# Attention steps: query and key bias as a three-row product, output product from rounded parts

**Trace summary.** One profiled execution on the slowest core, in us unless ns is written; L12 is line 12 of the kernel. 1 busy time (PEld: TensorE's weight loads), 2 busy tenths in 40 slices (PEclk: granted clock), 3 DMA queues, 4 the chain that ended last, 5 costly groups with the idle time before them and its releaser, 6 DMA issues.

```text
span 351.8 us, 9223 instructions
## 1 busy us (share of the span) xinstructions
PE 258.4 (73%) x3413; PEld 213.5 (61%) x3429; DVE 245.3 (70%) x677; ACT 156.1 (44%) x356; POOL 206.0 (59%) x191
## 2 busy tenths in 40 slices
PE   1867938865999999998630112399999989989890
PEld 0655826744676766766410001289999988989890
DVE  3896583598898999999667777544855949557340
ACT  2185816231454544534207600335856836647350
POOL 4749463542565756755201650435889898898743
PEclk9998985986899999999855555569999999999997
DMA  8991000260010000001029530114274675746122
GB/s 252 375 383 65 1 0 0 95 268 2 17 34 21 29 16 15 32 19 34 17 49 329 190 119 2 30 31 151 31 271 77 225 178 148 268 61 193 16 34 30
DMA packets 24737, 36.09 MB, mean 103 GB/s; under 512 B 1920, under 2 KB 19328, under 8 KB 24576
## 3 DMA queue, kind: packets, MB, share of 16 engines
q1 hardware_dynamic: 21632, 31.45, 26.0%
q0 software_dynamic: 3072, 4.20, 7.1%
HBM read 29.35 MB, written 6.29 MB: 101 GB/s over the span
## 4 chain that ended last, share of the span: by engine, by line
DVE 39%; PE 36%; issue 12%; POOL 4%; ACT 3%; DMA 2%; DVEq 1%; SPq 1%; POOLq 0%; ACTq 0%
PE bank L1623 11%; PE bank L1615 8%; DVE CTX L1176 4%; DVE X L1061 3%; PE bank L1357 3%; DVE CTX L1297 3%; PE bank L1449 3%; DVE X L1040 2%; POOL W2l L611 2%; DVE mx L1046 2%; DVE X L1050 2%; PE bank L1488 2%; DVE X L1036 2%; ACT X L738 2%; PE bank L1367 2%
## 5 line engine op out<-in xcount | busy, mean ns | idle before, releaser
L611 POOL TENSOR_TENSOR W2l<-V,W2h 128x1024 fp32r<-128x1024 f32 x16 | 42.1, 2631 | 0.0
L571 POOL TENSOR_TENSOR X<-X,cf 128x512 f32<-128x512 f32 x16 | 16.6, 1040 | 41.5 <-DVE X L1040 37.5
L1623 PE MATMUL bank<-W2h,rounded 128*128 128x256 f32 x128 | 37.0, 289 | 3.5 <-POOL W2l L611 3.5
L1615 PE MATMUL bank<-XETf,CTX 128*128 128x256 f32 x128 | 39.3, 389 | 0.1
L1615 PE MATMUL bank<-rounded,W1h 128*128 128x256 f32 x128 | 38.4, 382 | 0.0
L641 POOL DMA_INDIRECT out<-CTX,IDX x16 | 28.5, 1780 | 14.3 <-DVE CTX L1297 12.2
L1623 PE MATMUL bank<-W2h,HMl 128*128 128x256 f32 x128 | 35.8, 280 | 0.0
L1623 PE MATMUL bank<-W2l,rounded 128*128 128x256 f32 x128 | 35.7, 279 | 0.0
L1449 PE MATMUL bank<-rounded,XTh 128*128 128x512 f32 (+1 forms) x128 | 32.3, 378 | 0.8 <-issue 0.8
L1488 PE MATMUL bank<-w_o,AT 128*128 128x264 f32 x64 | 24.8, 482 | 10.7 <-DVE X L1065 4.4
L807 ACT ACTIVATE bank<-bank,cols 128x256 f32<-128x256 f32 x64 | 26.0, 444 | 14.9 <-PE bank L1615 12.5
(11 more groups left out here) (211 smaller groups left out, 722.1 us busy)
## 6 DMA issues: line engine op xcount, KB each, us to landing
CTX<-in_w SPq DMA_DIRECT2D x16, 512.0 KB, 6.8
V<-in_w SPq DMA_DIRECT2D x8, 1024.0 KB, 5.8
CTX<-in_ctx SPq DMA_DIRECT2D x4, 1024.0 KB, 11.8
X<-in_x SPq DMA_DIRECT2D x4, 512.0 KB, 6.4
out<-RES SPq DMA_DIRECT2D x16, 128.0 KB, 1.7
normed_rows<-RES SPq DMA_DIRECT2D x4, 512.0 KB, 2.9
CTX<-in_b SPq DMA_DIRECT2D x1, 1024.0 KB, 9.4
V<-in_w_qkv SPq DMA_DIRECT2D x1, 768.0 KB, 13.6
```

The source lines that it names most:

```text
L611: nc.gpsimd.tensor_tensor(W2l[:, f, :], W2[:, j, f, :], W2h[:, f, :].bitcast(F32), ALU.subtract).then_inc(w2l_ready, 1)
L1615: last = nc.tensor.matmul(bank[f // 2][:, (f % 2) * CAP:(f % 2 + 1) * CAP], w[:, f * P:(f + 1) * P], x, start=k == 0, stop=k == len(passes ...
L1623: last = nc.tensor.matmul(bank[4 + h][:, 0:D], x[:, f, h * P:(h + 1) * P], w[:, f, :], start=f == 0 and k == 0, stop=f == FC - 1 and k == ...
```

**Timings so far.**

- median of 3 runs: 354.45 us (353.82 to 354.52)
- profiled execution, its own time: 353.67 us
- span of the profiled execution: 351.8 us
- TensorE matmul busy: 258.4 us, 73%
- VectorE busy: 245.3 us, 70%
- ScalarE busy: 156.1 us, 44%
- GpSimd busy: 206.0 us, 59%
- chain that ended last: DVE 39%, PE 36%, issue 12%, POOL 4%, ACT 3%

**Computes.**

```python
def _L0_attn_ref(x, norm_w, Wq, bq, Wk, bk, Wv, bv, Wo, bo):
    xn = x * jax.lax.rsqrt(jnp.mean(x * x, axis=-1, keepdims=True) + EPS) * norm_w
    q = (xn @ Wq.T + bq).reshape(B, T, H, hd).transpose(0, 2, 1, 3)
    k = (xn @ Wk.T + bk).reshape(B, T, H, hd).transpose(0, 2, 1, 3)
    v = (xn @ Wv.T + bv).reshape(B, T, H, hd).transpose(0, 2, 1, 3)
    scores = jnp.einsum('bhqd,bhkd->bhqk', q, k) * scale
    scores = jnp.where(causal, -jnp.inf, scores)
    attn = jax.nn.softmax(scores, axis=-1)
    out = jnp.einsum('bhqk,bhkd->bhqd', attn, v)
    out = out.transpose(0, 2, 1, 3).reshape(B, T, D)
    out = out @ Wo.T + bo
    return xn + out
```

**Modification.** The query and key bias no longer is an addition on VectorE. It is written as three bf16 rows, which sum to the fp32 bias, and TensorE adds them into bank 2 as the first product of each tile; VectorE transposes straight out of the bank. The three bf16 rows are made once, on GpSimd, ahead of the context's gains. For tiles 0 to 13 the output product is made as three products of rounded parts: ScalarE rounds the values (ATh), GpSimd subtracts to get the rest (ATl), and the weights are split once before the steps. Tiles 14 and 15 keep the plain fp32 product. GpSimd's steps are put in another order, so that the first operation of the residual lies between the sum and the subtraction.

```diff
-        QK, QKT0, KE, SC, ST, QKT1 = (X[:, t:t + n, :].rearrange("p t d -> p (t d)")
-                                      for t, n in ((0, 2), (2, 2), (4, 2), (8, 2), (10, 2), (12, 2)))
+        QKT0, KE, SC, ST, QKT1 = (X[:, t:t + n, :].rearrange("p t d -> p (t d)")
+                                      for t, n in ((2, 2), (4, 2), (8, 2), (10, 2), (12, 2)))
...
+        ATh = sb("ATh", [P, DC, P], F32R)
+        ATl = sb("ATl", [P, DC, P], F32R)
+        wh_o = sb("wh_o", [P, DC, D + NE], F32R)
+        wl_o = sb("wl_o", [P, DC, D + NE], F32R)
+        bqk_parts = sb("bqk_parts", [P, 2 * D], BF16)
+        bqk_left = sb("bqk_left", [P, 2 * D])
...
-            first_rows, other_rows = slice(0, row_at["g_init"][1]), slice(row_at["g_init"][1], NROW)
+            first_rows, other_rows = slice(0, row_at["bqk"][1]), slice(row_at["bqk"][1], NROW)
...
+            def rows_in_three(b, b_parts, b_left, step_done, parts_done):
+
                 mid, low = slice(2 * S, P), slice(3 * S, P)
-                nc.gpsimd.tensor_copy(b_in_parts[:, :], b).then_inc(b_in_step, 1)
-                pool.wait_ge(b_in_step, 1)
-                nc.gpsimd.tensor_tensor(b_in_left[:, :], b, b_in_parts[:, :], ALU.subtract).then_inc(b_in_step, 1)
-                pool.wait_ge(b_in_step, 2)
-                nc.gpsimd.tensor_copy(b_in_parts[mid, :], b_in_left[mid, :]).then_inc(b_in_step, 1)
-                pool.wait_ge(b_in_step, 3)
-                nc.gpsimd.tensor_tensor(b_in_left[low, :], b_in_left[low, :], b_in_parts[low, :], ALU.subtract).then_inc(b_in_step, 1)
-                pool.wait_ge(b_in_step, 4)
-                nc.gpsimd.tensor_copy(b_in_parts[low, :], b_in_left[low, :]).then_inc(b_in_ready, 1)
-                pool.wait_ge(b_in_ready, 1)
+                nc.gpsimd.tensor_copy(b_parts[:, :], b).then_inc(step_done, 1)
+                pool.wait_ge(step_done, 1)
...
-            b_in_rows()
+            rows_in_three(row("b_in"), b_in_parts, b_in_left, b_in_step, b_in_ready)
+            rows_in_three(row("bqk"), bqk_parts, bqk_left, bqk_step, bqk_ready)
...
-            def residual(t, j):
+            def residual_start(t, j):
 
                 pool.wait_ge(xa_ready, t + 1)
                 nc.gpsimd.tensor_tensor(XW[:, :], XA[:, j, :], row("norm_w"), ALU.mult).then_inc(xw_step, 1)
+
+            def residual(t, j, started=False):
+
+                if not started:
+                    residual_start(t, j)
...
+            pool.wait_ge(woh_ready, 1)
+            nc.gpsimd.tensor_tensor(wl_o[:, :, :], w_o[:, :, :], wh_o[:, :, :].bitcast(F32), ALU.subtract).then_inc(wol_ready, 1)
+
+            def values_left(t):
+
+                pool.wait_ge(ath_ready, t + 1)
+                if later(t, 1):
+                    pool.wait_ge(o_done, t)
+                nc.gpsimd.tensor_tensor(ATl[:, :, :], AT[:, :, :], ATh[:, :, :].bitcast(F32), ALU.subtract).then_inc(atl_ready, 1)
 
             def values_out(t):
 
                 pool.wait_ge(parts_ready, t + 1)
                 if later(t, 1):
+                    pool.wait_ge(atl_ready, min(t, WHOLE_FROM) if isinstance(t, int) else t)
+                if isinstance(t, int) and t > WHOLE_FROM:
                     pool.wait_ge(o_done, t)
                 nc.gpsimd.tensor_tensor(AT[:, :, :].rearrange("p c q -> p (c q)"), head_parts[:, 0, :], head_parts[:, 1, :], ALU.add).then_inc(at_ready, 1)
 
             def step(n, j):
                 if live(n - 3) and not (isinstance(n, int) and n == NT + 2):
                     values_out(n - 3)
+                if live(n + 1):
+                    residual_start(n + 1, (j + 1) % 2)
+                if live(n - 3) and not whole(n - 3):
+                    values_left(n - 3)
                 if live(n):
                     spread(n, j)
                 if live(n + 1):
-                    residual(n + 1, (j + 1) % 2)
+                    residual(n + 1, (j + 1) % 2, True)
 
             attention_steps(pool, step)
 
@@ -757,11 +794,23 @@
             normed(1, 1)
...
+            act.wait_ge(wo_ext_ready, 1)
+            nc.scalar.activation(wh_o[:, :, :], w_o[:, :, :], ACT.Copy).then_inc(woh_ready, 1)
             act.wait_ge(wl_ready, DC)
+
+            def values_rounded(t):
+
+                act.wait_ge(at_ready, t + 1)
+                if later(t, 1):
+                    act.wait_ge(o_done, t)
+                    act.wait_ge(atl_ready, t)
+                nc.scalar.activation(ATh[:, :, :], AT[:, :, :], ACT.Copy).then_inc(ath_ready, 1)
 
             def step(n, j):
                 if live(n - 3):
                     outputs(n - 3)
+                    if not whole(n - 3):
+                        values_rounded(n - 3)
                 if live(n):
...
-                nc.vector.tensor_tensor(QK[:, :], bank[2][:, :], row("bqk"), ALU.add).then_inc(qk_ready, 1)
                 if later(t, 2):
                     dve.wait_ge(s_done, t - 1)
-                dve.wait_ge(qk_ready, t + 1)
-                nc.vector.transpose(QKT[j % 2][:, :, :, :].rearrange("p a b c -> p (a b c)"), QK[:, :]).then_inc(qkt_ready, 1)
+                nc.vector.transpose(QKT[j % 2][:, :, :, :].rearrange("p a b c -> p (a b c)"), bank[2][:, :]).then_inc(qkt_ready, 1)
...
             def qkv(t):
+                if later(t, 1):
+                    pe.wait_ge(qkt_ready, t)
+                else:
+                    pe.wait_ge(bqk_ready, 1)
+                nc.tensor.matmul(bank[2][:, :], bf16c("rows_of_three"), bqk_parts[:, :], start=True, stop=False)
                 pe.wait_ge(xt_ready, t + 1)
                 if later(t, 1):
-                    pe.wait_ge(qk_ready, t)
                     pe.wait_ge(v_ready, t)
                 else:
                     pe.wait_ge(router_split, 2)
@@ -1446,7 +1497,7 @@
                     for k, (x, w, c) in enumerate(passes):
                         if k == 2 * DC:
                             pe.wait_ge(xtl_ready, t + 1)
-                        last = nc.tensor.matmul(to, x[:, c, :], w[:, c, part], start=k == 0, stop=k == len(passes) - 1)
+                        last = nc.tensor.matmul(to, x[:, c, :], w[:, c, part], start=k == 0 and part.start > 0, stop=k == len(passes) - 1)
                 last.then_inc(qkv_done, 1)
...
-            def output(t, c):
+            def output(t, half):
+
+                if whole(t):
+                    output_whole(t, half)
+                    return
+                if half == 0:
+                    pe.wait_ge(ath_ready, t + 1)
+                    if later(t, 1):
+                        pe.wait_ge(x2_ready, t)
+                    else:
+                        pe.wait_ge(wol_ready, 1)
+                passes = [(x, w, c) for x, w in ((ATh, wh_o), (ATh, wl_o), (ATl, wh_o)) for c in range(DC)]
+                for k in range(3 * half, 3 * half + 3):
+                    x, w, c = passes[k]
+                    if k == 2 * DC:
+                        pe.wait_ge(atl_ready, t + 1)
+                    last = nc.tensor.matmul(bank[7][:, 0:D + NE], x[:, c, :], w[:, c, :], start=k == 0, stop=k == len(passes) - 1)
+                if half:
+                    last.then_inc(o_done, 1)
+
+            def output_whole(t, c):
                 if c == 0:
```

More of the change, by code:

```diff
@@ L311, in perceiver @@
         qkv_done = sem("qkv_done")
-        qk_ready = sem("qk_ready")
+        bqk_step = sem("bqk_step")
+        bqk_ready = sem("bqk_ready")
+        woh_ready = sem("woh_ready")
+        wol_ready = sem("wol_ready")
+        ath_ready = sem("ath_ready")
+        atl_ready = sem("atl_ready")
         qkt_ready = sem("qkt_ready")
@@ L422, in live, with whole @@
             return not isinstance(t, int) or 0 <= t < NT
+        WHOLE_FROM = NT - 2
+        def whole(t):
+            return isinstance(t, int) and t >= WHOLE_FROM
         def indices_of(e):
@@ L504, in blocks @@
                                         f32c("own").rearrange("p (b s) -> p b s", b=BT), ALU.mult).then_inc(gt_ready, 1)
-            def b_in_rows():
-                b = row("b_in")
+            def rows_in_three(b, b_parts, b_left, step_done, parts_done):
                 mid, low = slice(2 * S, P), slice(3 * S, P)
-                nc.gpsimd.tensor_copy(b_in_parts[:, :], b).then_inc(b_in_step, 1)
-                pool.wait_ge(b_in_step, 1)
-                nc.gpsimd.tensor_tensor(b_in_left[:, :], b, b_in_parts[:, :], ALU.subtract).then_inc(b_in_step, 1)
-                pool.wait_ge(b_in_step, 2)
-                nc.gpsimd.tensor_copy(b_in_parts[mid, :], b_in_left[mid, :]).then_inc(b_in_step, 1)
-                pool.wait_ge(b_in_step, 3)
-                nc.gpsimd.tensor_tensor(b_in_left[low, :], b_in_left[low, :], b_in_parts[low, :], ALU.subtract).then_inc(b_in_step, 1)
-                pool.wait_ge(b_in_step, 4)
-                nc.gpsimd.tensor_copy(b_in_parts[low, :], b_in_left[low, :]).then_inc(b_in_ready, 1)
-                pool.wait_ge(b_in_ready, 1)
+                nc.gpsimd.tensor_copy(b_parts[:, :], b).then_inc(step_done, 1)
```

(9 more changed lines are left out.)

**After the run.** Change in run time: -0.78%.

The changed kernel takes 350.83 us in the median of 11 executions, the kernel before 353.74 us in the runs beside it. The ratio is 0.9922 with a 95% interval of 0.9896 to 0.9948, so 1.8 to 3.7 us less. A second comparison gave 0.9915 (0.9880 to 0.9950).

The account below looks back on a forecast made before the run. VectorE bounds the attention step at 6.30 us, then TensorE at about 5.9 us: 5.2 us over 13 steps, plus 1.5 us from early steps, minus 1.2 us costs, gives 5.5 us below 354.45: 349.0 us, range 345.5 to 353.0 us.

Parts of the forecast that it names:

- That VectorE's addition was on the chain, and TensorE would take over: Attention steps: removing VectorE's 656 ns bias addition leaves VectorE about 5.65 us; TensorE becomes the bound, step about 5.9 us.
- TensorE's own work of 5.8 to 5.9 us a step: Attention steps: TensorE's work stays at this size after the change and becomes the bound, with some waiting left.
- The sizes of the two products: TensorE, per tile: output product 1.49 us in fp32, 1.08 us as rounded products; three-row bias product adds 0.34 us.
- The first steps: Attention steps 0 to 3, where VectorE also makes the late context: may give 1.5 us more.
- The costs: Rounding output weights before the steps, longer bias split on GpSimd, and the last tiles: together about 1.2 us lost.
- The forecast way to be slower: Values' chain of GpSimd sum (996 ns), ScalarE rounding, GpSimd subtraction sets the step, 0.3 us longer: about 358.5 us; slower 0.11.

Follow-up runs that it names:

- A second comparison: The changed kernel run again without an edit, against the kernel before: 351.34 us, ratio 0.9915 (0.9880 to 0.9950).
- The output part alone: Against the changed kernel, query and key bias back as VectorE's addition, bias rows not split; rounded output product and GpSimd's new order stay: 358.43 us, ratio 1.0148.
- the bias part alone: Against the changed kernel, output product plain fp32 for all tiles, no rounding or subtractions, GpSimd's steps in old order; bias product stays: 354.73 us, ratio 1.0024.

**Why the prediction was right in its direction, and which steps of it missed.**

**The main cause.** Before the change the attention step is VectorE's work without a pause, and TensorE waits 0.25 us a step for it. The change takes the addition of the query and key bias, 0.65 us, off VectorE, and the step then ends on TensorE, whose work is 6.03 us: 6.33 us became 6.03 us by the starts of TensorE's pieces, 6.35 became 6.07 us in the mean of nine steps. With three of TensorE's products a tile left out and all else kept, the step fell on to 5.85 us, which shows that TensorE's work was the bound (VectorE works without a wait at that step). With the bias moved to TensorE but the output product left in plain fp32, the step was 6.25 us in the mean, as TensorE's work then is 6.21 us, and the kernel took 354.73 us (ratio 1.0024, 0.9989 to 1.0060): 0.10 us a step is not resolved in the time.

**That VectorE's addition was on the chain, and TensorE would take over** was right. Forecast was a step of 5.9 us; measured 6.07 us.

**TensorE's own work of 5.8 to 5.9 us a step** was the step of the prediction that failed. It was read from the busy share of two steps, 11.84 of 12.80 us, as if the rest were waiting. By the starts of its pieces TensorE waited 0.25 us of 6.33 us, so its work was 6.08 us. The remainder is gaps between products that belong to the sequence: the changed kernel's TensorE waits for no other engine and still is busy for 11.75 of 12.05 us only. This term alone turned 0.4 us a step into 0.28 us.

**The sizes of the two products** missed both ways. Forecast was 0.41 us less for the output and 0.34 us more for the bias, from busy times. Measured: 0.15 us less and 0.10 us more. Busy times of pipelined products overlap: by them the rounded output product is even the dearer one, 1.57 against 1.49 us a tile, while the chain of waits has 1.19 us for its two halves and 1.35 us for the fp32 ones. That the two errors nearly cancelled (0.07 us less forecast, 0.05 us less measured) was luck.

**The first steps** gave more than the 1.5 us forecast: from the start of the attention to tile 4 the traces have 44.2, 44.2 and 45.6 us against 47.2 and 47.7 us. Up to the scores of tile 2 VectorE also makes the late context. There the whole addition comes back, and its wait with it: 1.0 us up to the scores of tile 0, then 0.8 us in each of two steps.

**The costs** of 1.2 us, set against the gain for the split of the bias rows, the rounding of the weights and the last tiles, were about 0.3 us ahead of the attention, and nothing that shows at its end, where the last two steps are 0.4 us shorter. The split of the bias rows did stretch VectorE's operations beside it, from 0.70 and 0.45 us to 1.06 and 0.90 us, but moving the split away brought 0.7 us of trace and no timed gain (351.26 us against 351.34 us).

**The forecast way to be slower**, a step set by the chain of sum, rounding and subtraction through GpSimd and ScalarE, did not come. With the bias left on VectorE and only the output product changed, that chain was made 0.8 us longer by one more wait (GpSimd's sum began 1.23 us after its residual instead of 0.39 us), and the step got shorter, 6.18 us instead of 6.61 us. The sum of 996 ns that this fear rested on is itself a stretched one: kept apart from VectorE's product of the exponentials with their inverse sums, it takes 0.72 us.

But a danger was there in another form that the prediction did not see. The output part alone made the kernel slower, 358.43 us (ratio 1.0148, 1.0116 to 1.0179), with a step of 6.61 us, because VectorE's product of the exponentials with their inverse sums ran beside GpSimd's sum and took up to 1.21 us. Kept apart by one wait, it takes 0.69 us, and the kernel 352.49 us. Of these 5.9 us the traces put 4.4 us in the steps between tiles 4 and 15; 2.6 us are a late gather of GpSimd behind the attention (it began 2.8 us after GpSimd was free, and 0.9 us after it with the wait), whose cause is not shown.

In the kernel before, VectorE's product takes 0.84 us in the mean, as GpSimd's last addition of the residual begins ahead of it, so a part of the old step was such a collision. In the changed kernel VectorE waits for TensorE's scores, begins that product 0.05 us ahead of GpSimd, and GpSimd bears the delay, where it has 0.7 us to spare. So the two parts don't add. In the steady step the bias part alone gives 0.10 us, the output part alone costs 0.26 us, and together they give 0.28 us.

The order of the two starts decides who pays: 0.05 us ahead, VectorE takes 0.69 us and GpSimd's sum 1.23 us; 0.07 us behind, VectorE takes 1.20 us and the sum 0.72 us. The Trainium skill, page "SBUF — State Buffer", section "Who interferes with whom", has this as a rule: a VectorE instruction with two SBUF inputs contends with a GpSimd instruction that reads SBUF, and the order in which the two are issued decides which one blocks. The traces agree.

**The time.** Forecast 349.0 us (345.5 to 353.0 us), measured 350.83 us. A gain of 5.5 us was forecast and 2.9 us came, with an interval of 1.8 to 3.7 us. The three traces of the changed kernel average 347.7 us of span against 352.3 us of the two before, which is 4.6 us. The traces overstate the gain: the three traced executions of the changed kernel were 1.3 us faster than its median, and the two before 0.4 us slower than theirs. With the clock that TensorE was granted, the time of an execution goes up and down, and the gain is there at like clock (mean granted clock over the whole execution; 23 executions of the changed kernel, 65 of the kernel before):

| mean granted clock | changed kernel | kernel before |
|---|---|---|
| 0.875 to 0.880 | 8 executions, 349.0 us | 5 executions, 352.4 us |
| 0.871 to 0.873 | 3 executions, 350.8 us | 38 executions, 353.1 us |
| 0.854 to 0.868 | 12 executions, 352.1 us | 22 executions, 354.6 us |

Two of the changed kernel's traces are from the first line and one from the second; both of the kernel before are from the second. The stages where three executions with the same steady steps differ are the landing of w_in (8.0 to 9.4 us), the steps about tile 3 (granted clock 0.66 to 0.83) and the experts (120.7 to 121.5 us). With the three products left out, the ten executions timed all had 0.853 to 0.868 and the median was 350.85 us, no less than the changed kernel's; at like clock they average 1.5 us less (350.6 against 352.1 us). Why the clock differs between executions of one kernel, and between the kernels, is not shown.

**What to carry to other kernels.**

Take TensorE's work per step from the starts of its pieces in the timeline or the chain, not from its busy time: here the busy share hid gaps that didn't go away, and the busy times of overlapped products didn't add. When a saturated engine is freed, look up how long the next one waits today (here 0.25 us a step): that, and what the change adds to or takes from the next one's own work, is the gain, and not the length of the removed operation. Before work moves to GpSimd, see which VectorE operations with both inputs in SBUF will run beside it, and which of the two will start first; one wait that put them apart shortened the step from 6.61 to 6.18 us. And before a gain is read from a few traces, look at which of the timed executions they are: here their difference was 4.6 us and that of the medians 2.9 us.

**What the runs showed of the hardware.**

- A VectorE product with both inputs in SBUF and a GpSimd operation on tiles in SBUF hold each other up, and the order of their starts decides who pays: differences of 0.05 to 0.08 us in the start moved about 0.5 us from one engine to the other. A GpSimd operation of 128x8 took 650 ns beside such a product and 202 ns elsewhere. The subtraction of the maximum, which VectorE reads from PSUM, took 0.69 us in every kernel, beside GpSimd's operations too.
- VectorE's transpose of 128x512 took 0.67 us from PSUM in the steady steps and 0.71 us from SBUF, so the direct one cost nothing.
- VectorE's maximum over the scores took 0.69 us when VectorE had waited for TensorE ahead of it and 0.65 us when it had not.
